# A decoder layer on eight cores: square roots on ACT with reciprocals on DVE, table sets loaded by hand, the first layernorm centred on ACT, POOL's product made to wait for the query weights

## The chip, the cores and the metric

The kernel runs on all 8 cores of one Trainium2 chip, one sequence of the batch on each core; the cores don't talk to each other. The time is that of the slowest core in device microseconds, the median over the runs. PE is the matrix engine (its clock has two levels, 1.2 and 2.4 GHz), DVE the vector engine, ACT the engine for activations, POOL the general one, SP the one that issues the DMAs. "PEld" are PE's weight loads.

## What is computed

A decoder layer with the layernorm behind each part, for x of (8, 128, 256):

```
x  = layernorm(x + attention(x))          # causal, 16 heads of 16, K and V through latents of 64
x  = layernorm(x + cross(x, ctx, mask))   # 16 heads of 8, written in (channel, time) of 128 x 256
y  = square(relu(x @ up)) @ down + (x @ expert) * (sum of the two largest of x @ gate)
ln = (y - mean) / sqrt(var + 1e-5) * gamma + beta
x  = layernorm(x + ln)
```

So there are four layernorms and four roots 1 / sqrt(var + eps), each for 128 rows: number 0 behind the attention, 1 behind the cross-attention, 2 inside the feed-forward, 3 at the end.

## The kernel before

All inputs of a core are loaded once by SP at the start; the result leaves with one DMA. The rest is one long program for each engine, with the order written out by hand and semaphores between the engines. Every engine takes its instructions in order.

PE does the projections, scores, transposes and sums. Where it would wait, `warm(n)` (L345) fills the time with n matmuls of ones, which compute nothing that is used. DVE takes row maxima, reciprocals of the softmax sums, and the layernorm statistics. ACT takes the exps and many copies from PSUM, all with functions of one table set; its table load is put in automatically ahead of its first activation. POOL multiplies by masks and takes the power.

A layernorm goes so. `variance(k, y)` (L710) on DVE takes `bn_stats` and `bn_aggr`, which give mean and variance in `moments`, and adds epsilon into `var_eps`. `rstd_of(k)` (L276) on POOL raises `var_eps` to the power -0.5 into `rstd`. `normal` (L715) on DVE subtracts the mean and multiplies by `rstd`.

Number 0 is split: DVE centres Y1 (PSUM) into `x1_mid` (L799), and multiplies the query weights of the cross-attention by the root into `wq2` (L803), so that PE can multiply `x1_mid` with `wq2` (L562) with the root applied to the weights' rows. That works since in the layer's cross-attention the 128 rows of x are the channels. POOL multiplies `x1_mid` by the root into `x1` (L320), which is added as the residual much later (L589), and then puts the pieces of v2 in their places (L329). Ahead of L562 PE runs `warm(40)`.

Number 1: DVE centres into `x2_mid` (L823); PE turns it (L610) behind `warm(22)`; ACT and DVE copy one half each of the turned tile; the root comes in later through `scale` (its square, L825) and through POOL's `x2` (L336). Between them and the end: `relu` on ACT, `hid` on DVE, the products L618, L624 and L632. `route` (DVE, L837) is the sum of the two largest gates times `scale`; `moe` (ACT, L697) takes it as its scale.

Numbers 2 and 3 are at the end, one behind the other: statistics of `y3`, then `g3` = (y3 - mean) * gamma, `y4` = g3 * root + `x2_beta` (L850), statistics of `y4`, and `res`.

Of the kernel before, what the change touches and what calls it, by code (L numbers as in the profile page):

```python
# [27 lines left out]
ALU = mybir.AluOpType  # L28
ACT = mybir.ActivationFunctionType
# [13 lines left out]
P = 128  # L43
# [59 lines left out]
def build(nc, consts, front, wq, kv_up, row, cross, out_proj, expert, up, down, out):  # L103
    es = ExitStack()
    with es:
# [21 lines left out]
        ident_b = sb("ident_b", [P, P], BF16)  # L127
        causal_b = sb("causal_b", [P, P], BF16)
        ones_b = nc.const_aps.tensor(1.0, [P, P], BF16)
        neg_half = sb("neg_half", [P, 1])  # L130
        ident_f = c_sb[:, C_IDENT:C_IDENT + P]
        mask_t = row_sb[:, R_MASK:R_MASK + DIM]

# [11 lines left out]
        att1 = sb("att1", [P, DIM])  # L145
        att1_t = sb("att1_t", [P, KC, P])
        xo = sb("xo", [P, DIM])
        x1_mid = sb("x1_mid", [P, DIM])
        x1 = sb("x1", [P, DIM])
        wq2 = sb("wq2", [P, 2 * UNIT, STRIP])  # L150
        wk2 = sb("wk2", [P, 2 * UNIT, STRIP])
# [31 lines left out]
        stats = sb("stats", [P, 4, 6])  # L183
        y3_stats = sb("y3_stats", [P, KC, 6])
        moments = sb("moments", [P, 4, 2])
        var_eps = sb("var_eps", [P, 4])
        rstd = sb("rstd", [P, 4])


# [37 lines left out]
        raw1_ready, raw1_t_mm = sem("raw1_ready"), sem("raw1_t_mm")  # L227
        att1_ready, att1_t_mm, att1_t_ready = sem("att1_ready"), sem("att1_t_mm"), sem("att1_t_ready")
        y1_mm, xo_ready, x1_ready = sem("y1_mm"), sem("xo_ready"), sem("x1_ready")
        x1_mid_ready, wq2_ready, x2_mid_ready, scale_ready = sem("x1_mid_ready"), sem("wq2_ready"), sem("x2_mid_ready"), sem("scale_ready")  # L230
        var_ready, rstd_ready = sem("var_ready"), sem("rstd_ready")
        masks_ready, nmax2_cleared, wk2_cleared, wq2_cleared, wk2_ready = (
            sem("masks_ready"), sem("nmax2_cleared"), sem("wk2_cleared"), sem("wq2_cleared"), sem("wk2_ready"))
        k2_mm, v2_mm, k2_ready, k2_row_ready = sem("k2_mm"), sem("v2_mm"), sem("k2_ready"), sem("k2_row_ready")
# [31 lines left out]
        def _(pool):  # L266
# [6 lines left out]
                ins.then_inc(pool_chain, 1)  # L273
                pool.wait_ge(pool_chain, steps)

            def rstd_of(k):  # L276
                pool.wait_ge(var_ready, k + 1)
                nc.gpsimd.tensor_tensor(rstd[:, k:k + 1], var_eps[:, k:k + 1], neg_half[:, :], ALU.pow).then_inc(rstd_ready, 1)  # L278
                pool.wait_ge(rstd_ready, k + 1)

            link(nc.gpsimd.memset(neg_half[:, :], -0.5))
            nc.gpsimd.memset(v1[:, :, :], 1.0).then_inc(v1_ones, 1)
            pool.wait_ge(v1_ones, 1)
            nc.gpsimd.memset(wk2[:, :, :], 0.0).then_inc(wk2_cleared, 1)
# [29 lines left out]
            for g in range(GROUPS):  # L314
                pool.wait_ge(k2_ready, g // 2 + 1)
                nc.gpsimd.tensor_tensor(k2_row[:, g, :], k2[:, g // 2, :], mask_k[:, g % 2, :], ALU.mult).then_inc(k2_row_ready, 1)  # L316
                pool.wait_ge(k2_row_ready, g + 1)
            rstd_of(0)
            pool.wait_ge(x1_mid_ready, 1)
            nc.gpsimd.tensor_tensor(x1[:, :], x1_mid[:, :], rstd[:, 0:1].broadcast_to([P, DIM]), ALU.mult).then_inc(x1_ready, 1)  # L320
            pool.wait_ge(x1_ready, 1)

            pool.wait_ge(v2_raw_ready, 1)
# [1 line left out]
            for c in range(KC):  # L325
                heads = v2_raw[:, c, :].rearrange("s (r j p d) -> s r j p d", p=2, j=UNIT, d=HEAD2)
                for half in range(2):
                    for r in range(2):
# [2 lines left out]
                            cross_sb[:, X_MASK + c:X_MASK + c + 1].unsqueeze(2).broadcast_to([P, UNIT, HEAD2]), ALU.mult).then_inc(v2_ready, 1)  # L331
                        pieces += 1
                        pool.wait_ge(v2_ready, pieces)
            rstd_of(1)
            pool.wait_ge(x2_mid_ready, 1)
            nc.gpsimd.tensor_tensor(x2[:, :], x2_mid[:, :], rstd[:, 1:2].broadcast_to([P, DIM]), ALU.mult).then_inc(x2_ready, 1)  # L336
            pool.wait_ge(x2_ready, 1)
            nc.gpsimd.tensor_tensor(x2_beta[:, :], x2[:, :], row_sb[:, R_BETA:R_BETA + DIM], ALU.add).then_inc(x2_beta_ready, 1)
            pool.wait_ge(x2_beta_ready, 1)
            rstd_of(2)  # L340
            rstd_of(3)

        @block.tensor
        def _(pe):
# [209 lines left out]
            project1(0)  # L554
            turn_att1(1)
            project1(1)
            warm(40)

            pe.wait_ge(x1_mid_ready, 1)
            pe.wait_ge(wq2_ready, 1)  # L560
            for r in range(2):
                nc.tensor.matmul(Q2_MM[r][:, 0:DIM], wq2[:, r * UNIT:(r + 1) * UNIT, :].rearrange("c j w -> c (j w)"), x1_mid[:, :],  # L562
                                 start=True, stop=True).then_inc(q2_mm, 1)
            warm(8, V)
            pe.wait_ge(q2_ready, 1)
# [69 lines left out]
        @block.scalar  # L635
        def _(act):
            def copy(dst, src, scale=1.0):
                return nc.scalar.activation(dst, src, ACT.Copy, scale=scale)

            def exp1(u):  # L640

                act.wait_ge(nmax1_ready, u + 1)
                for j in range(UNIT):
                    h = UNIT * u + j
                    ins = nc.scalar.activation(e1[:, u, j, :], S1[u][:, j * P:(j + 1) * P], ACT.Exp, bias=nmax1[:, h:h + 1])  # L645
                ins.then_inc(e1_ready, 1)

            def sums1(u):
                act.wait_ge(pv1_mm, u + 1)
                copy(raw1[:, u, :], (M, V)[u % 2][:, 0:P]).then_inc(raw1_ready, 1)  # L650

            def turned_att1(c):
                act.wait_ge(att1_t_mm, c + 1)
                copy(att1_t[:, c, :], ATT1_T[c]).then_inc(att1_t_ready, 1)

            def exp2(n):
                act.wait_ge(t2_mm, WEIGHTED.index(n) + 1)
                nc.scalar.activation(p2[:, n, :, :].rearrange("p c t -> p (c t)"), T2_HOME[n][0], ACT.Exp).then_inc(p2_ready, 1)  # L658

            act.wait_ge(lat_mm, 1)  # L660
            copy(lat[:, :], M[:, 0:P]).then_inc(lat_ready, 1)
            act.wait_ge(k1_mm, 1)
            copy(k1[:, :, :].rearrange("p c k -> p (c k)"), T[1][:, 0:DIM], HEAD1 ** -0.5).then_inc(k1_ready, 1)
            act.wait_ge(wq_in, 16)
            act.wait_ge(q1_mm, 2)
            nc.scalar.activation(q1_flat[:, :], Q1_LATE, ACT.Identity, bias=wq_sb[:, Q_BIAS + 1:Q_BIAS + 2]).then_inc(q1_flat_ready, 1)  # L666
            act.wait_ge(v1_mm, 1)
            act.wait_ge(v1_ones, 1)
            copy(v1[:, :, 0:HEAD1], M[:, 0:DIM].rearrange("p (h d) -> p h d", h=HEADS)).then_inc(v1_ready, 1)
            exp1(0)  # L670
# [12 lines left out]
            for n in WEIGHTED[0:HEADS - 1]:
                exp2(n)
            act.wait_ge(t2_mm, HEADS)
            for c in range(KC):
                nc.scalar.activation(p2[:, HEADS - 1, c, :], T2_HOME[HEADS - 1][0][:, c * DIM:(c + 1) * DIM], ACT.Exp).then_inc(p2_ready, 1)
            act.wait_ge(pv2_mm, 2)
            copy(raw2[:, 1, :], SUMS2[1]).then_inc(raw2_last, 1)
            act.wait_ge(x2_t_mm, 1)  # L690
            copy(x2_t[:, 0, :], X2_T[0]).then_inc(x2_t_ready, 1)
            for n in range(FFN_PIECES):
                act.wait_ge(up_mm, n + 1)
                nc.scalar.activation(relu[:, 2 * n:2 * n + 2, :].rearrange("p f k -> p (f k)"), UP[n], ACT.Relu).then_inc(relu_ready, 1)  # L694
            act.wait_ge(expert_mm, 1)
            act.wait_ge(route_ready, 1)
            nc.scalar.activation(moe[:, :], S[0][:, 0:DIM], ACT.Copy, scale=route[:, 0:1]).then_inc(moe_ready, 1)  # L697

        @block.vector
        def _(dve):  # L700
# [8 lines left out]

            def variance(k, y):  # L710
                link(nc.vector.bn_stats(stats[:, k, :], y))
                link(nc.vector.bn_aggr(moments[:, k, :], stats[:, k, :]))
                nc.vector.tensor_scalar(var_eps[:, k:k + 1], moments[:, k, 1:2], EPS, None, ALU.add).then_inc(var_ready, 1)  # L713

            def normal(k, dst, y):  # L715
                dve.wait_ge(rstd_ready, k + 1)
                return nc.vector.tensor_scalar(dst, y, moments[:, k, 0:1], rstd[:, k:k + 1], ALU.subtract, ALU.mult)

            def queries1(u):
# [66 lines left out]
            for half in range(2):  # L786
# [9 lines left out]
            dve.wait_ge(y1_mm, 1)  # L796
            variance(0, Y1)

            nc.vector.tensor_scalar(x1_mid[:, :], Y1, moments[:, 0, 0:1], None, ALU.subtract).then_inc(x1_mid_ready, 1)  # L799
            dve.wait_ge(rstd_ready, 1)  # L800
            dve.wait_ge(wq2_cleared, 1)
            dve.wait_ge(cross_in, 16)
            nc.vector.tensor_scalar(wq2[:, :, 0:BASE], cross_sb[:, X_WQ:X_WQ + SEQ].rearrange("c (s w) -> c s w", w=BASE), rstd[:, 0:1], None,  # L803
                                    ALU.mult).then_inc(wq2_ready, 1)

            for r in range(2):
                dve.wait_ge(q2_mm, r + 1)
# [13 lines left out]
            variance(1, M[:, 0:DIM])  # L821

            nc.vector.tensor_scalar(x2_mid[:, :], M[:, 0:DIM], moments[:, 1, 0:1], None, ALU.subtract).then_inc(x2_mid_ready, 1)  # L823
            dve.wait_ge(rstd_ready, 2)
            nc.vector.tensor_tensor(scale[:, :], rstd[:, 1:2], rstd[:, 1:2], ALU.mult).then_inc(scale_ready, 1)  # L825
            dve.wait_ge(x2_t_mm, 2)
            nc.vector.tensor_copy(x2_t[:, 1, :], X2_T[1]).then_inc(x2_t_late, 1)
# [11 lines left out]
            for half in range(KC):  # L839
# [1 line left out]
                dve.wait_ge(down_mm, half + 1)  # L841
                link(nc.vector.scalar_tensor_tensor(y3[:, columns], DOWN[half], scale[:, 0:1], moe[:, columns], ALU.mult, ALU.add))
                link(nc.vector.bn_stats(y3_stats[:, half, :], y3[:, columns]))
            link(nc.vector.bn_aggr(moments[:, 2, :], y3_stats[:, :, :]))
            nc.vector.tensor_scalar(var_eps[:, 2:3], moments[:, 2, 1:2], EPS, None, ALU.add).then_inc(var_ready, 1)
            link(nc.vector.scalar_tensor_tensor(g3[:, :], y3[:, :], moments[:, 2, 0:1], row_sb[:, R_GAMMA:R_GAMMA + DIM],
                                                ALU.subtract, ALU.mult))
            dve.wait_ge(rstd_ready, 3)
            dve.wait_ge(x2_beta_ready, 1)
            link(nc.vector.scalar_tensor_tensor(y4[:, :], g3[:, :], rstd[:, 2:3], x2_beta[:, :], ALU.mult, ALU.add))  # L850
            variance(3, y4[:, :])
            normal(3, res[:, :], y4[:, :]).then_inc(res_ready, 1)


# [50 lines left out]
```

## Time and profile before

| | |
|---|---|
| median of 3 runs | 66.27 us (66.2 to 66.32) |
| the profiled execution | 66.78 us, of which the span, from the first to the last instruction of the slowest core, is 64.7 |
| spans of the eight cores | 63.5 to 64.7 us |
| busy share of the span | PE 83%, PEld 65%, DVE 52%, ACT 32%, POOL 25% |
| chain that ended last | PE 67%, DVE 12%, DMA 8%, issue 3%, ACT 1%, POOL 1% |

The shares of the chain say which engine's work ended last at each moment, followed back from the last instruction. PE's share holds the warming matmuls (121 of them, 9.7 us busy in all).

### The profile page before, as it was taken

To read this page: it belongs to the slowest core of one execution; us is meant where nothing else is said; L and a number is where in the kernel's file an instruction comes from. 1 tells how busy PE (TensorE), PEld (TensorE's weight loads), DVE (VectorE), ACT (ScalarE), POOL (GpSimd) and SP (SyncE) were. 2 spreads that over 40 slices of the span, in tenths; PEclk is the share of its full clock that TensorE was granted. 3 is DMA by queue.
4 is the path that set the end of the run, shared out by engine and by line. 5 is a ranking of instruction groups with operands and counts; after the bars stand their busy time and mean duration, and the time that the engine had idled before them with its cause. 6 is when DMAs were issued, how large, how long until landed. Compare 5 with 4: busy or idle time off the path is not lost.

```text
span 64.7 us, 1361 instructions; the slowest of 8 cores (63.5 to 64.7 us)
## 1 busy us (share of the span) xinstructions
PE 53.7 (83%) x537; PEld 41.8 (65%) x537; DVE 33.5 (52%) x80; ACT 20.8 (32%) x53; POOL 16.2 (25%) x37
## 2 busy tenths in 40 slices
PE   5989939999998799999998999999499999980000
PEld 5968619998755597965765663655298999970000
DVE  0000296489963174399999892024355245127720
ACT  5201600997742100000093379790201242200000
POOL 5880292040296057500000000000008300003030
PEclk9999999999999999999999999999999999999955
DMA  0897897999960000000000000000000000000002
GB/s 0 189 274 127 227 305 139 252 335 304 352 245 30 0 0 10 0 0 0 0 5 0 0 0 10 0 0 0 0 10 0 0 0 0 5 0 0 0 0 81
DMA packets 1590, 4.69 MB, mean 73 GB/s; under 512 B 176, under 2 KB 560, under 8 KB 1328
## 3 DMA queue, kind: packets, MB, share of 16 engines
q1 hardware_dynamic: 1584, 4.61, 25.7%
q8 instruction: 4, 0.07, 0.4%
q14 instruction: 2, 0.02, 0.1%
HBM read 4.48 MB, written 0.13 MB: 71 GB/s over the span
## 4 chain that ended last, share of the span: by engine, by line
PE 67%; DVE 12%; DMA 8%; issue 3%; SPq 2%; ACT 1%; POOL 1%; POOLq 0%; DVEq 0%
DMA c_sb<-in_consts 8%; PE T L348 6%; PE T L618 6%; PE T L430 5%; DVE nmax L748 4%; PE D L430 3%; PE D L363 3%; PE T L471 3%; PE D L471 3%; PE T L439 3%; PE V L632 3%; PE D L632 3%; PE T L363 3%; PE T L372 3%; PE T L409 2%
## 5 line engine op out<-in xcount | busy, mean ns | idle before, releaser
L278 POOL TENSOR_TENSOR rstd<-var_eps,neg_half 128x1 f32<-128x1 f32 x4 | 2.3, 576 | 34.5 <-DVE var_eps L713 25.9
L348 PE MATMUL T<-const-bfloat16-1.0 128*128 128x128 bf16 x121 | 9.7, 240 | 0.8 <-PEq L899 0.8
L348 PEld LDWEIGHTS T<-const-bfloat16-1.0 128*128 128x128 bf16 x121 | 8.7, 110 | 2.0 <-issue 1.8
L439 PE MATMUL T<-q_row,k_row 32*128 32x256 f32 x32 | 6.6, 397 | 0.0
L430 PE MATMUL T<-k_row,q 32*128 32x256 f32 x36 | 6.5, 394 | 0.0
L748 DVE TENSOR_REDUCE nmax<-T 128x2 f32<-128x512 f32 x9 | 5.8, 682 | 0.0
L658 ACT ACTIVATE p<-T 128x512 f32<-128x512 f32 x7 | 4.2, 596 | 2.8 <-PE D L439 2.0
L430 PE MATMUL D<-k_row,q 32*128 32x256 f32 x20 | 4.5, 397 | 0.3 <-issue 0.3
L658 ACT ACTIVATE p<-V 128x512 f32<-128x512 f32 x2 | 1.2, 608 | 10.8 <-PE V L439 10.8
L430 PEld LDWEIGHTS T<-k_row,q 32*128 32x128 f32 x36 | 4.1, 184 | 0.6 <-issue 0.5
L439 PEld LDWEIGHTS T<-q_row,k_row 32*128 32x128 f32 x32 | 4.1, 184 | 0.4 <-DVE q_row L754 0.4
L771 DVE CAST ident_b<-c_sb 128x128 bf16<-128x128 f32 x1 | 0.2, 226 | 7.6 <-DMA c_sb<-in_consts 7.6
L748 DVE TENSOR_REDUCE nmax<-D 128x2 f32<-128x512 f32 x5 | 3.4, 685 | 1.4 <-PE D L430 1.1
L316 POOL TENSOR_TENSOR k_row<-k,mask_k 128x256 f32<-128x256 f32 x4 | 2.9, 726 | 3.7 <-ACT k L677 3.5
L618 PE MATMUL T<-x_t,up_sb 128*128 128x128 f32 x32 | 3.8, 278 | 0.0
L618 PEld LDWEIGHTS T<-x_t,up_sb 128*128 128x128 f32 x32 | 3.6, 192 | 0.1
L439 PE MATMUL D<-q_row,k_row 32*128 32x256 f32 x16 | 3.4, 398 | 0.0
L430 PEld LDWEIGHTS D<-k_row,q 32*128 32x128 f32 x20 | 2.7, 184 | 1.0 <-issue 0.8
L645 ACT ACTIVATE e<-D,nmax 128x128 f32<-128x128 f32 x8 | 2.2, 368 | 3.4 <-DVE nmax L728 3.4
L831 DVE TENSOR_TENSOR hid<-relu 128x256 f32<-128x256 f32 x4 | 1.7, 426 | 2.9 <-ACT relu L694 2.9
L300 POOL TENSOR_TENSOR q<-q_flat,wq_sb 128x512 f32<-128x512 f32 x2 | 2.1, 1070 | 2.7 <-ACT q_flat L666 2.6
L733 DVE COPY e_t<-T 128x512 f32<-128x512 f32 x4 | 2.7, 682 | 0.0
(150 smaller groups left out, 114.9 us busy)
## 6 DMA issues: line engine op xcount, KB each, us to landing
up_sb<-in_up SPq DMA_DIRECT2D x1, 1024.0 KB, 14.4
down_sb<-in_down SPq DMA_DIRECT2D x1, 1024.0 KB, 15.1
row_sb<-in_row SPq DMA_DIRECT2D x1, 576.0 KB, 9.5
op_sb<-in_out_proj SPq DMA_DIRECT2D x1, 384.0 KB, 7.4
cross_sb<-in_cross SPq DMA_DIRECT2D x1, 323.0 KB, 6.5
expert_sb<-in_expert SPq DMA_DIRECT2D x1, 264.0 KB, 14.4
wq_sb<-in_wq SPq DMA_DIRECT2D x1, 261.0 KB, 3.4
front_sb<-in_front SPq DMA_DIRECT2D x1, 256.0 KB, 3.3
```

What stands on the lines that cost most here:

```text
L278: nc.gpsimd.tensor_tensor(rstd[:, k:k + 1], var_eps[:, k:k + 1], neg_half[:, :], ALU.pow).then_inc(rstd_ready, 1)
L316: nc.gpsimd.tensor_tensor(k2_row[:, g, :], k2[:, g // 2, :], mask_k[:, g % 2, :], ALU.mult).then_inc(k2_row_ready, 1)
L348: nc.tensor.matmul(to[:, 0:P], ones_b, ones_b, start=True, stop=True)
L363: mm = nc.tensor.matmul(S1[u][:, j * P:(j + 1) * P], q1[:, u, j, :], k1[:, u * UNIT // TILE1, :], start=False, stop=(j == UNIT - 1), skip_ ...
L430: mm = nc.tensor.matmul(S2_HOME[n][0][:, c * DIM:(c + 1) * DIM], q2[rows, g // 2, c * P:(c + 1) * P], k2_row[rows, g, :], start=True, stop ...
L439: mm = nc.tensor.matmul(T2_HOME[n][0][:, c * DIM:(c + 1) * DIM], k2_row[rows, g, c * P:(c + 1) * P], q2_row[rows, g, :], start=True, stop= ...
L471: mm = nc.tensor.matmul(SUMS2[g // 2][STRIP * j:STRIP * (j + 1), :], v2[:, c, n, :], p2[:, n, c, :], start=(g % 2 == 0 and c == 0), stop=( ...
L618: mm = nc.tensor.matmul(UP[f // 2][:, f % 2 * P:(f % 2 + 1) * P], up_sb[:, c, f * P:(f + 1) * P], x2_t[:, c, :], start=(c == 0), stop=(c = ...
L632: mm = nc.tensor.matmul(DOWN[half], hid[:, f, :], down_sb[:, f, half * P:(half + 1) * P], start=(f == 0), stop=(f == IC - 1))
L658: nc.scalar.activation(p2[:, n, :, :].rearrange("p c t -> p (c t)"), T2_HOME[n][0], ACT.Exp).then_inc(p2_ready, 1)
L733: nc.vector.tensor_copy(e1_t[:, u, :, :].rearrange("p j k -> p (j k)"), T[0][:, (u % 2) * BANK:(u % 2 + 1) * BANK]).then_inc(e1_t_ready, 1)
L748: nc.vector.reduce_max(nmax2[:, g, :, STRIP * j + MAX_AT + g % 2], S2_HOME[n][0].rearrange("p (c s) -> p c s", c=KC), axis=AX.X, negate=Tr ...
```

## The change

The power on POOL is replaced by a square root on ACT (`deviation`, with epsilon as its bias) and a reciprocal on DVE (`root`); the add of epsilon on DVE goes. Since the square root lies in another table set than the exp, the four table loads are written by hand: exp at the start, sqrt behind the attention's last copy, exp behind `x1_neg`, sqrt behind the last exp of the cross-attention. The centring of number 0 goes to ACT as mean - y (`x1_neg`, the sign turned), and the query weights and `x1` are multiplied by -1 as well, in the same operations. POOL's `x1` waits for `wq2_ready`. `warm(40)` becomes `warm(26)`.

```
-            def rstd_of(k):
-                pool.wait_ge(var_ready, k + 1)
-                nc.gpsimd.tensor_tensor(rstd[:, k:k + 1], var_eps[:, k:k + 1], neg_half[:, :], ALU.pow).then_inc(rstd_ready, 1)
-                pool.wait_ge(rstd_ready, k + 1)
-
-            link(nc.gpsimd.memset(neg_half[:, :], -0.5))
+            nc.gpsimd.memset(eps[:, :], EPS).then_inc(eps_set, 1)
+            pool.wait_ge(eps_set, 1)
...
-            rstd_of(0)
-            pool.wait_ge(x1_mid_ready, 1)
-            nc.gpsimd.tensor_tensor(x1[:, :], x1_mid[:, :], rstd[:, 0:1].broadcast_to([P, DIM]), ALU.mult).then_inc(x1_ready, 1)
+            pool.wait_ge(wq2_ready, 1)
+            pool.wait_ge(x1_neg_ready, 1)
+            nc.gpsimd.tensor_scalar(x1[:, :], x1_neg[:, :], rstd[:, 0:1], -1.0, ALU.mult, ALU.mult).then_inc(x1_ready, 1)
...
-            rstd_of(1)
+            pool.wait_ge(rstd_ready, 2)
...
-            rstd_of(2)
-            rstd_of(3)
...
-            warm(40)
-
-            pe.wait_ge(x1_mid_ready, 1)
+            warm(26)
+
+            pe.wait_ge(x1_neg_ready, 1)
             pe.wait_ge(wq2_ready, 1)
             for r in range(2):
-                nc.tensor.matmul(Q2_MM[r][:, 0:DIM], wq2[:, r * UNIT:(r + 1) * UNIT, :].rearrange("c j w -> c (j w)"), x1_mid[:, :],
+                nc.tensor.matmul(Q2_MM[r][:, 0:DIM], wq2[:, r * UNIT:(r + 1) * UNIT, :].rearrange("c j w -> c (j w)"), x1_neg[:, :],
...
+            def deviation(k):
+
+                act.wait_ge(moments_ready, k + 1)
+                nc.scalar.activation(sd[:, k:k + 1], moments[:, k, 1:2], ACT.Sqrt, bias=eps[:, 0:1]).then_inc(sd_ready, 1)
+
+            nc.scalar.preload_act_table_set("exp_and_others")
             act.wait_ge(lat_mm, 1)
...
             turned_att1(1)
+            nc.scalar.preload_act_table_set("sqrt_and_others")
+            act.wait_ge(eps_set, 1)
+            deviation(0)
+            nc.scalar.activation(x1_neg[:, :], Y1, ACT.Identity, bias=moments[:, 0, 0:1], scale=-1.0).then_inc(x1_neg_ready, 1)
+            nc.scalar.preload_act_table_set("exp_and_others")
             for n in WEIGHTED[0:HEADS - 1]:
                 exp2(n)
             act.wait_ge(t2_mm, HEADS)
             for c in range(KC):
                 nc.scalar.activation(p2[:, HEADS - 1, c, :], T2_HOME[HEADS - 1][0][:, c * DIM:(c + 1) * DIM], ACT.Exp).then_inc(p2_ready, 1)
+            nc.scalar.preload_act_table_set("sqrt_and_others")
             act.wait_ge(pv2_mm, 2)
             copy(raw2[:, 1, :], SUMS2[1]).then_inc(raw2_last, 1)
+            deviation(1)
...
             nc.scalar.activation(moe[:, :], S[0][:, 0:DIM], ACT.Copy, scale=route[:, 0:1]).then_inc(moe_ready, 1)
+            deviation(2)
+            deviation(3)
...
-                link(nc.vector.bn_aggr(moments[:, k, :], stats[:, k, :]))
-                nc.vector.tensor_scalar(var_eps[:, k:k + 1], moments[:, k, 1:2], EPS, None, ALU.add).then_inc(var_ready, 1)
+                nc.vector.bn_aggr(moments[:, k, :], stats[:, k, :]).then_inc(moments_ready, 1)
+                dve.wait_ge(moments_ready, k + 1)
+
+            def root(k):
+                dve.wait_ge(sd_ready, k + 1)
+                nc.vector.reciprocal(rstd[:, k:k + 1], sd[:, k:k + 1]).then_inc(rstd_ready, 1)
+                dve.wait_ge(rstd_ready, k + 1)
...
-            nc.vector.tensor_scalar(x1_mid[:, :], Y1, moments[:, 0, 0:1], None, ALU.subtract).then_inc(x1_mid_ready, 1)
-            dve.wait_ge(rstd_ready, 1)
+            root(0)
             dve.wait_ge(wq2_cleared, 1)
             dve.wait_ge(cross_in, 16)
-            nc.vector.tensor_scalar(wq2[:, :, 0:BASE], cross_sb[:, X_WQ:X_WQ + SEQ].rearrange("c (s w) -> c s w", w=BASE), rstd[:, 0:1], None,
-                                    ALU.mult).then_inc(wq2_ready, 1)
+            nc.vector.tensor_scalar(wq2[:, :, 0:BASE], cross_sb[:, X_WQ:X_WQ + SEQ].rearrange("c (s w) -> c s w", w=BASE), rstd[:, 0:1], -1.0,
+                                    ALU.mult, ALU.mult).then_inc(wq2_ready, 1)
...
             nc.vector.tensor_scalar(x2_mid[:, :], M[:, 0:DIM], moments[:, 1, 0:1], None, ALU.subtract).then_inc(x2_mid_ready, 1)
-            dve.wait_ge(rstd_ready, 2)
+            root(1)
```

For number 2 `root(2)` stands behind `g3` and ahead of the wait for `x2_beta`; for number 3 `root(3)` stands ahead of `normal`. Number 2's add of epsilon (L845) goes too.

## Rows read from the trace of the kernel before

**Rows 1.** Chain that ended last, first layernorm: start us, length us, what

```profile
22.30 2.35 PE T L348 x40
24.65 0.14 issue
```

**Rows 2.** Timeline of DVE, first layernorm: start us, length us, instruction, idle before

```profile
22.80 0.18 DVE L712 BATCH_NORM_AGGREGATE moments<-stats 128x2 f32<-128x6 f32 x1
23.02 0.15 DVE L713 TENSOR_SCALAR var_eps<-moments 128x1 f32<-128x1 f32 x1
23.09 0.47 DVE L799 TENSOR_SCALAR x_mid<-T,moments 128x256 f32<-128x256 f32 x1
23.90 0.74 DVE L803 TENSOR_SCALAR wq<-cross_sb,rstd 128x128 f32<-128x128 f32 x1 [0.34 <-POOL rstd L278]
```

**Rows 3.** Timeline of POOL, first head products and first layernorm

```profile
7.64 2.22 POOL L300 TENSOR_TENSOR q<-q_flat,wq_sb 128x512 f32<-128x512 f32 x2 [2.63 <-ACT q_flat L666]
...
23.32 0.55 POOL L278 TENSOR_TENSOR rstd<-var_eps,neg_half 128x1 f32<-128x1 f32 x1 [2.75 <-DVE var_eps L713]
23.95 0.61 POOL L320 TENSOR_TENSOR x<-x_mid,rstd 128x256 f32<-128x256 f32 x1
```

**Rows 4.** Chain that ended last, second layernorm

```profile
47.63 1.29 PE T L348 x22
48.92 0.03 issue
```

**Rows 5.** Timeline of DVE, from the second layernorm to the end

```profile
48.42 0.47 DVE L823 TENSOR_SCALAR x_mid<-M,moments 128x256 f32<-128x256 f32 x1
...
54.62 0.22 DVE L837 SCALAR_TENSOR_TENSOR route<-top,scale 128x1 f32<-128x1 f32 x1
...
58.77 0.21 DVE L844 BATCH_NORM_AGGREGATE moments<-y_stats 128x2 f32<-128x12 f32 x1
...
60.05 0.49 DVE L850 SCALAR_TENSOR_TENSOR y<-g,rstd,x_beta 128x256 f32<-128x256 f32 x1 [0.50 <-DVE g L846]
...
61.03 0.18 DVE L712 BATCH_NORM_AGGREGATE moments<-stats 128x2 f32<-128x6 f32 x1
...
62.13 0.41 DVE L717 TENSOR_SCALAR res<-y,moments,rstd 128x256 f32<-128x256 f32 x1 [0.73 <-POOL rstd L278]
```

**Rows 6.** Timeline of ACT, from its table load to its last instruction

```profile
0.73 1.28 ACT L638 ACT_TABLE_LOAD   x1 [0.73 <-PEq L899]
...
21.27 0.28 ACT L638 ACTIVATE att_t<-T 128x128 f32<-128x128 f32 x1 [0.90 <-PE T L404]
32.34 0.60 ACT L658 ACTIVATE p<-V 128x512 f32<-128x512 f32 x1 [10.80 <-PE V L439]
...
43.02 0.68 ACT L687 ACTIVATE p<-T 128x256 f32<-128x256 f32 x2
45.35 0.38 ACT L638 ACTIVATE raw<-D 128x256 f32<-128x256 f32 x1 [1.65 <-PE D L471]
...
54.94 0.47 ACT L697 ACTIVATE moe<-D,route 128x256 f32<-128x256 f32 x1 [1.03 <-DVE route L837]
```

**Rows 7.** Groups of ACT by shape: count, busy us, mean ns, idle before

```profile
L645 ACT ACTIVATE e<-D,nmax 128x128 f32<-128x128 f32 x8 | 2.2, 368 | 3.4 <-DVE nmax L728 3.4
...
L677 ACT ACTIVATE k<-D,cross_sb 128x256 f32<-128x256 f32 x2 | 0.8, 472 | 0.0
```

**Rows 8.** Timeline of DVE, start and attention

```profile
7.61 0.23 DVE L771 CAST ident_b<-c_sb 128x128 bf16<-128x128 f32 x1 [7.61 <-DMA c_sb<-in_consts]
7.75 1.07 DVE L772 CAST causal_b<-c_sb 128x128 bf16<-128x128 f32 x1
...
15.69 0.40 DVE L785 TENSOR_SCALAR mask_q<-row_sb,c_sb 128x256 f32<-128x256 f32 x1
...
18.89 0.21 DVE L741 RECIPROCAL rden<-D 128x8 f32<-128x8 f32 x1 [0.54 <-PE D L398]
```

**Rows 9.** One stretch: length, busy us of PE, PEld, DVE, ACT, POOL, clock, DMA

```profile
22.30:24.79 2.49, 2.35 (x41) 2.21 (x38) 1.90 (x5) 0.00 (x0) 1.32 (x3) 1.00 0.00 0
```

More of the change, by code:

```diff
@@ L129, in build @@
         ones_b = nc.const_aps.tensor(1.0, [P, P], BF16)
-        neg_half = sb("neg_half", [P, 1])
+        eps = sb("eps", [P, 1])
         ident_f = c_sb[:, C_IDENT:C_IDENT + P]
@@ L147, in build @@
         xo = sb("xo", [P, DIM])
-        x1_mid = sb("x1_mid", [P, DIM])
+        x1_neg = sb("x1_neg", [P, DIM])
         x1 = sb("x1", [P, DIM])
@@ L185, in build @@
         moments = sb("moments", [P, 4, 2])
-        var_eps = sb("var_eps", [P, 4])
+        sd = sb("sd", [P, 4])
         rstd = sb("rstd", [P, 4])
@@ L229, in build @@
         y1_mm, xo_ready, x1_ready = sem("y1_mm"), sem("xo_ready"), sem("x1_ready")
-        x1_mid_ready, wq2_ready, x2_mid_ready, scale_ready = sem("x1_mid_ready"), sem("wq2_ready"), sem("x2_mid_ready"), sem("scale_ready")
-        var_ready, rstd_ready = sem("var_ready"), sem("rstd_ready")
+        x1_neg_ready, wq2_ready, x2_mid_ready, scale_ready = sem("x1_neg_ready"), sem("wq2_ready"), sem("x2_mid_ready"), sem("scale_ready")
+        moments_ready, sd_ready, rstd_ready = sem("moments_ready"), sem("sd_ready"), sem("rstd_ready")
+        eps_set = sem("eps_set")
         masks_ready, nmax2_cleared, wk2_cleared, wq2_cleared, wk2_ready = (
@@ L711, in variance @@
                 link(nc.vector.bn_stats(stats[:, k, :], y))
-                link(nc.vector.bn_aggr(moments[:, k, :], stats[:, k, :]))
-                nc.vector.tensor_scalar(var_eps[:, k:k + 1], moments[:, k, 1:2], EPS, None, ALU.add).then_inc(var_ready, 1)
+                nc.vector.bn_aggr(moments[:, k, :], stats[:, k, :]).then_inc(moments_ready, 1)
[4 more added lines that the diff above has]
+                dve.wait_ge(rstd_ready, k + 1)
             def normal(k, dst, y):
-                dve.wait_ge(rstd_ready, k + 1)
                 return nc.vector.tensor_scalar(dst, y, moments[:, k, 0:1], rstd[:, k:k + 1], ALU.subtract, ALU.mult)
@@ L843, in _ @@
                 link(nc.vector.bn_stats(y3_stats[:, half, :], y3[:, columns]))
-            link(nc.vector.bn_aggr(moments[:, 2, :], y3_stats[:, :, :]))
-            nc.vector.tensor_scalar(var_eps[:, 2:3], moments[:, 2, 1:2], EPS, None, ALU.add).then_inc(var_ready, 1)
+            nc.vector.bn_aggr(moments[:, 2, :], y3_stats[:, :, :]).then_inc(moments_ready, 1)
+            dve.wait_ge(moments_ready, 3)
             link(nc.vector.scalar_tensor_tensor(g3[:, :], y3[:, :], moments[:, 2, 0:1], row_sb[:, R_GAMMA:R_GAMMA + DIM],
                                                 ALU.subtract, ALU.mult))
-            dve.wait_ge(rstd_ready, 3)
+            root(2)
             dve.wait_ge(x2_beta_ready, 1)
@@ L851, in _ @@
             variance(3, y4[:, :])
+            root(3)
             normal(3, res[:, :], y4[:, :]).then_inc(res_ready, 1)
```

## The prediction

> **What bounds the kernel now.** I read the chain that ended last first, in order of time. Around the first layernorm it says: PE's second product into Y1 ends at 22.30, then come 40 warming matmuls on PE to 24.65, 0.14 in which PE takes up what is behind them, and at 24.79 the query product of the cross-attention [rows 1]. So there the fill itself ends last. The timeline of DVE shows what it covers: the moments end at 22.98, the variance plus epsilon at 23.17, the centring runs beside them, and the scaled query weights `wq2` run from 23.90 to 24.64, in time for the fill's end by 0.01 only [rows 1, 2]. Both must go if anything is to come sooner. Between 23.17 and 23.90 lies POOL's power, 23.32 to 23.87, and its way there and back [rows 3].
>
> Around the second layernorm it is the fill too: 22 matmuls from 47.63 to 48.92, 0.03 of issue, then the turn of `x2_mid` [rows 4]; `x2_mid` is ready at 48.89 [rows 5]. The root of that layernorm is on no path that ends last: it is wanted by POOL's `x2` and for the scale of `route` at 54.62 [rows 5]. Behind the last product there is no PE work, and the chain goes through DVE and POOL one by one: the third and the fourth root are waited for in full, 0.50 ahead of `y4` and 0.73 ahead of `res` [rows 5]. ACT has nothing between 21.55 and 32.34, nothing between 43.70 and 45.35, and nothing at all behind `moe` at 55.41 [rows 6]. That is where the loads and roots are put.
>
> **The first layernorm, part by part.** Off the path go the add of epsilon and the power. On it come ACT's square root and DVE's reciprocal.
> The square root is 128x1 with a pointer bias. No such row exists. ACT with a pointer bias takes 368 ns for 128 elements and 472 for 256 (copies of `k2`) [rows 7]: 0.81 ns an element, so about 0.26 for one. Bounds: 0.15 (the shortest DVE row of that width) and 0.37. I take 0.27. The way from DVE to ACT: `route` ends at 54.84, `moe` starts at 54.94, so at most 0.10 [rows 5, 6]; the way from POOL to DVE is 23.87 to 23.90, so 0.03 [rows 2, 3]. I take 0.05 there and 0.03 back. The reciprocal of 128x8 takes 0.21 [rows 8]; 128x1 adds take 0.15 [rows 2]; I take 0.16.
> So: moments 22.98, root 23.03 to 23.30, reciprocal 23.33 to 23.49, `wq2` from 23.52.
>
> `wq2` takes 0.74 now although it writes 128 elements, while a `tensor_scalar` on 256 between the same memories takes 0.40 [rows 2, 8]. POOL's `x1` product runs from 23.95 to 24.56, inside it, and `wq2` ends 0.08 behind that product [rows 3]. The start shows the same thing: the cast of the identity takes 0.23, the cast of the same shape behind it 1.07, from 7.75 to 8.82, while POOL's first head product runs, which by half of its row ends at 8.75 [rows 3, 8]. I read both as DVE held until POOL is done. With POOL kept waiting for `wq2`, the price is between 0.23 (that cast) and 0.40; I take 0.30. `wq2` ends at 23.82, at 23.92 by the upper bound. POOL's `x1` then starts within 0.1 of where it does now, so the pieces of v2 behind it end as now; what they and `x1` feed, the weighted sums, comes behind the exps, which begin at 32.34 only [rows 6]. The extra multiplication by -1 in the two operations is in the same pass and I cost it at nothing.
>
> `x1_neg` is an ACT Identity with a pointer bias, 128x256 from PSUM: the `k2` row's 0.47 [rows 7]. It follows the root at 23.2 to 23.3 and ends at 23.7 to 23.8, beside DVE's reciprocal and `wq2`. It is just hidden: without that cover each tenth by which ACT is later than `wq2` is a tenth of the time. The exp load behind it has until 32.34 [rows 6].
>
> The fill: 40 matmuls take 2.35, so 0.059 each, and 26 end at 22.30 + 1.53 = 23.83; with the same 0.14 the query product starts at 23.97 [rows 1]. The operands are there at 23.82 to 23.92 and would release it by 23.97 as well. Gain 24.79 - 23.97 = 0.82. I take 0.80. Were `wq2` still 0.74 long, it would end at 24.26 and the product start near 24.31 to 24.41: gain about 0.43.
>
> **The loads.** A table load takes 1.28 [rows 6]. The one at the start stays where the automatic one was. The sqrt load can start when `att1_t` ends at 21.55 and ends at 22.83, 0.20 ahead of the first root. The last sqrt load starts behind the last exp at 43.70 and ends at 44.98, 0.37 ahead of the copy of `raw2` at 45.35 [rows 6]. So both cost nothing, by the length of the row alone. What this trace can't show is whether ACT takes work right at the end of that row: the only load is followed by 2.8 us of waiting. Below: nothing is gained by a load. Above: an unseen tail as long as the load again, 1.28.
> On this the Trainium skill, "ScalarE: Activation LUTs", section "What ACT_TABLE_LOAD costs", speaks against the change: it has the load at about 1283 ns, as the row does, and adds a DRAIN of about 1380 ns for every switch of set, 2.66 in all. By that figure the first root would wait until 24.21 and the copy of `raw2` until 46.36.
>
> **The second layernorm.** `x2_mid` loses the add ahead of it and comes 0.07 sooner, but the fill still ends at 48.92: 0.00 to 0.03, I take nothing. ACT's second root is queued ahead of the first `x2_t` copy; it runs from about 48.36 to 48.63, the copy waits for PE until 49.28, so the root is hidden. The reciprocal follows `x2_mid` on DVE (48.85 to 49.0), `scale` behind it, both ahead of the second copy of `x2_t` at 49.42.
>
> **The end.** Third root: moments end at 58.98; ACT is done by 59.30; `g3`, which ends at 59.55 now (`y4` starts at 60.05 behind 0.50 of idle), ends at 59.48, since the add that delays it by 0.07, as it does `x1_mid` (23.09 instead of 23.02), is gone; so `g3` is what ends last; reciprocal 59.51 to 59.67; `y4` at 59.71 where it is 60.05 [rows 2, 5]. Gain 0.34 (0.29 if the reciprocal takes 0.21).
> Fourth: moments to `res` is 61.21 to 62.13 = 0.92 now [rows 5]. After: 0.05 + 0.27 + 0.03 + 0.16 + 0.04 = 0.55. Gain 0.37; by the bounds of hop, root and reciprocal 0.17 to 0.50.
>
> **Sum.** 0.80 + 0 + 0.34 + 0.37 = 1.51. Between 24.8 and 58 everything hangs on PE, DVE and ACT in fixed order with all inputs landed, so the 0.80 is kept. The profiled execution took 66.78 with a span of 64.7 and would be 65.27; the median of the runs is 66.27, so 66.27 - 1.51 = 64.76.
>
> **Rivals.**
> (a) The load has a tail and the change loses. With 1.28 on each: the first root starts at 24.11 instead of 23.03, 1.08 later, so the query product is at 25.05, a loss of 0.26 where 0.80 was gained; `raw2`'s copy comes at 46.26, 0.91 late. The end still gives 0.71. Net +0.46: 66.7. It decides from a tail of about 1.05 on (0.85 lost in the first place, 0.68 in the second, against 1.51). For it: the tight slacks of 0.20 and 0.37. Against it: no row shows a tail.
> (b) POOL is not what stretches `wq2` (or `x1_neg` comes late instead, ACT's work being longer from a fresh load): gain 0.43 at the query product, sum 1.14, 65.1. Against it: two rows of two operations, each ending about 0.1 behind POOL's.
> (c) A short tail, 0.3 to 0.7, or a root nearer 0.5: 0.1 to 0.5 lost at the first product, up to 0.33 at `raw2`, 0.2 at the end: 65.0 to 65.9.
> (d) The clock. In the stretch of the fill PE is granted 2.4 GHz throughout (1.00), with 2.35 us of matmuls in 2.49 [rows 9]; the fill gets 14 matmuls shorter and the wait behind it stays 0.14. If ACT is late, PE idles for up to 1.1 there. I give this no term of its own.
>
> **How the numbers follow.** The forecast as worked out 0.70, (b) 0.08, (c) 0.10, (a) 0.12. The predicted time is the forecast's, 64.76. The range 64.4 to 65.4 takes in the bounds of the root, hop and reciprocal (64.5 to 65.0), (b), and half of (c); it leaves out (a) and the rest of (c). A measurement of this kernel tells 0.2% from no change, 0.13 us. Faster: 0.70 + 0.08 + nearly all of (c) + a little of (a) with a shorter tail = 0.87; same 0.03; slower 0.10.
>
> **What the profile after would show.** The sqrt load at about 21.6 and the first root at 23.0, not 24.1 or later; `wq2` at about 0.3 and not 0.74, with POOL's `x1` behind it; the query product 1.67 behind the end of Y1, where it is 2.49 now; the copy of `raw2` still right behind PE; `y4` 0.72 behind the third moments (1.07 now) and `res` 0.55 behind the fourth (0.92 now). An ACT that starts nothing for a microsecond behind a load would make the prediction wrong.

## The result, and the profile after

The changed kernel takes 64.64 us (median of 4 runs, 64.55 to 64.92) against 66.29 us for the kernel before on the same chip: a ratio of 0.972, with an interval of 0.967 to 0.978. The forecast was 64.76, range 64.4 to 65.4, faster. In some executions one core is delayed as a whole; the comparisons leave them out.

The time is that of the slowest core, and the cores reach the first layernorm at different moments, before and after the change: the statistics of Y1 start at 21.10 to 22.34 in the profile before (mean 21.50) and at 21.18 to 21.79 in the one after (mean 21.47). From that start to the start of `res`, six of eight cores need 39.79 to 39.81 before (the other two 40.05), and seven of eight 38.44 or 38.45 after (the other 38.67). So the change is worth 1.36 us of its own (39.80 less 38.44, the middle values). The medians differ by more, 1.65; in the profiled executions the slowest core also happened to start later before the change (22.34) than after it (21.79). I use this stretch, called **the stretch** below, and count from the start of the statistics of Y1, on an undisturbed core. `res` starts at 39.80 before and at 38.44 after.

| part | before | after | gain | predicted |
|---|---|---|---|---|
| statistics of Y1 to query product | 2.45 | 1.76 | 0.69 | 0.80 |
| second layernorm (end of y2 to third moments) | 11.35 | 11.29 | 0.06 | 0 |
| third moments to `y4` | 1.07 | 0.75 | 0.32 | 0.34 |
| fourth moments to `res` | 0.92 | 0.63 | 0.29 | 0.37 |
| sum | | | 1.36 | 1.51 |

The chain after, first layernorm (start us, length us, what), answers to [rows 1]:

```profile
21.79 0.44 DVE stats L721
22.23 0.02 issue
22.25 0.19 DVE moments L722
22.45 0.02 issue
22.47 0.02 ACTq L657
22.48 0.04 issue
22.53 0.30 ACT sd L658
22.83 0.03 issue
22.86 0.02 DVEq L726
22.88 0.04 issue
22.92 0.17 DVE rstd L727
23.10 0.02 issue
23.12 0.30 DVE wq L816
23.42 0.14 issue
23.55 1.10 PE T L557 x4
```

PE's second product into Y1 ends at 21.76, ahead of the first of these lines. Every step up to the query product is now DVE's or ACT's; the filling matmuls aren't in it. Two things stand out against the prediction: here each hop between ACT and DVE has a part of the queue in it (ACTq, DVEq) and takes 0.10, and the 0.14 ahead of the query product, which I had put behind the fill, is still there although PE is waiting.

ACT's timeline after answers to [rows 6]:

```profile
21.01 1.28 ACT L684 ACT_TABLE_LOAD   x1
22.53 0.29 ACT L658 ACTIVATE sd<-moments,eps 128x1 f32<-128x1 f32 x1 [0.23 <-DVE moments L722]
22.73 0.45 ACT L687 ACTIVATE x_neg<-T,moments 128x256 f32<-128x256 f32 x1
23.20 1.28 ACT L688 ACT_TABLE_LOAD   x1
...
42.48 1.28 ACT L694 ACT_TABLE_LOAD   x1
44.12 0.38 ACT L633 ACTIVATE raw<-D 128x256 f32<-128x256 f32 x1 [0.35 <-PE D L466]
...
59.63 0.29 ACT L658 ACTIVATE sd<-moments,eps 128x1 f32<-128x1 f32 x1 [1.62 <-DVE moments L722]
```

Both sqrt loads lie in idle time: the first starts right behind the last copy of the attention (ends at 21.00) and ends at 22.29, and the root waits for DVE's moments (22.43); the second ends at 43.76, and the copy of `raw2` waits for PE. The exp load starts 0.02 behind the end of `x1_neg` (23.18), so no further wait stands ahead of a load behind busy work either. The square root takes 0.29 (0.27 assumed), `x1_neg` 0.45.

DVE's and POOL's timelines, first layernorm, answer to [rows 2, 3]:

```profile
23.12 0.28 DVE L816 TENSOR_SCALAR wq<-cross_sb,rstd 128x128 f32<-128x128 f32 x1
```

```profile
23.57 0.48 POOL L317 TENSOR_SCALAR x<-x_neg,rstd 128x256 f32<-128x256 f32 x1 [3.57 <-DVE wq L816]
```

`wq2` takes 0.28 instead of 0.74; POOL's product is behind it, and `x1_neg` (to 23.18) is ready well ahead of `wq2`'s end. DVE at the end answers to [rows 5]:

```profile
57.48 0.21 DVE L857 BATCH_NORM_AGGREGATE moments<-y_stats 128x2 f32<-128x12 f32 x1
57.72 0.48 DVE L859 SCALAR_TENSOR_TENSOR g<-y,moments,row_sb 128x256 f32<-128x256 f32 x1
58.24 0.16 DVE L727 RECIPROCAL rstd<-sd 128x1 f32<-128x1 f32 x1
58.44 0.48 DVE L863 SCALAR_TENSOR_TENSOR y<-g,rstd,x_beta 128x256 f32<-128x256 f32 x1
...
59.42 0.18 DVE L722 BATCH_NORM_AGGREGATE moments<-stats 128x2 f32<-128x6 f32 x1
60.03 0.17 DVE L727 RECIPROCAL rstd<-sd 128x1 f32<-128x1 f32 x1 [0.43 <-ACT sd L658]
60.23 0.41 DVE L731 TENSOR_SCALAR res<-y,moments,rstd 128x256 f32<-128x256 f32 x1
```

The third reciprocal starts 0.04 behind `g3`, the root is no longer waited for; the fourth waits 0.43, where `res` waited 0.73 before.

### The profile page after: what moved, and what is told of

The parts are those of the page before. It is cut to its first block, busy times and chain, and to the rows that moved or that the text cites. A ratio compares the mean times of both kernels' runs of the same rounds, so it can differ in the third digit from the quotient of the medians.

```text
span 62.8 us, 1336 instructions; the slowest of 8 cores (62.2 to 62.8 us)
## 1 busy us (share of the span) xinstructions
PE 53.7 (86%) x523; PEld 42.1 (67%) x523; DVE 31.9 (51%) x79; ACT 26.2 (42%) x61; POOL 13.7 (22%) x33
## 4 chain that ended last, share of the span: by engine, by line
PE 79%; DVE 12%; ACT 3%; issue 2%; DVEq 0%; ACTq 0%
PE T L343 9%; PE T L613 6%; PE T L425 5%; DVE nmax L762 4%; PE D L425 3%; PE T L466 3%; PE D L466 3%; PE T L434 3%; PE V L627 3%; PE D L627 3%; PE T L358 3%; PE D L358 3%; PE T L367 3%; PE T L404 2%; PE M L495 2%
## 5 line engine op out<-in xcount | busy, mean ns | idle before, releaser
L343 PEld LDWEIGHTS T<-const-bfloat16-1.0 128*128 128x128 bf16 x107 | 8.2, 113 | 2.1 <-issue 1.8
L333 POOL TENSOR_TENSOR x<-x_mid,rstd 128x256 f32<-128x256 f32 x1 | 0.6, 612 | 21.2 <-DVE rstd L727 21.2
L658 ACT ACTIVATE sd<-moments,eps 128x1 f32<-128x1 f32 x4 | 1.2, 295 | 8.1 <-DVE moments L722 4.5
```

Source lines behind the costliest of these rows:

```text
L343: nc.tensor.matmul(to[:, 0:P], ones_b, ones_b, start=True, stop=True)
```

## The experiments

**1. Is `wq2` short because POOL is held?** The kernel of before with two edits:

```
             rstd_of(0)
+            pool.wait_ge(wq2_ready, 1)
             pool.wait_ge(x1_mid_ready, 1)
...
-            warm(40)
+            warm(26)
```

> The kernel of before with two edits only: POOL's x1 product waits for wq2, and 26 warming matmuls instead of 40. The power stays on POOL, the centring on DVE, no table set is switched. Theory (POOL's product stretches wq2): wq2 takes 0.28 to 0.30 instead of 0.74, the query product starts at about 2.0 counted from the start of the statistics instead of 2.45, res at 39.35 instead of 39.80. Rival (wq2 is shorter in the changed kernel for its own sake): wq2 keeps 0.74 and nothing is gained.

DVE, core 1:

```profile
21.51 0.43 DVE L712 BATCH_NORM_STATS2 stats<-T 128x6 f32<-128x256 f32 x1 [1.60 <-PE T L410]
...
23.07 0.29 DVE L804 TENSOR_SCALAR wq<-cross_sb,rstd 128x128 f32<-128x128 f32 x1 [0.34 <-POOL rstd L278]
```

`wq2` takes 0.29, the query product starts at 2.00, `res` at 39.34: 0.45 less. Ratio to before 0.992 (0.989 to 0.995). So a third of the whole gain is POOL's product out of `wq2`'s way, with nothing changed in the roots.

**2. Does the fill end last, as I read the chain?** The changed kernel with `warm(40)`:

> The changed kernel with 40 warming matmuls again ahead of the query product instead of 26. The prediction took the fill as what ends last in the kernel of before, and the 0.14 behind it as PE's own. If so, the fill ends at 2.32 counted from the start of the statistics, the query product starts at 2.46, res at 39.14, 0.70 later than in the changed kernel. Rival (the 0.14 was the way from DVE's wq2 to PE, and the fill needs no such gap): the query product starts at 2.33 to 2.35, res at 39.0 to 39.05, 0.6 later.

Timeline of PE, core 0, where the statistics start at 21.50:

```profile
23.42 0.40 PE L343 MATMUL T<-const-bfloat16-1.0 128*128 128x128 bf16 x4
...
23.65 0.43 PE L557 MATMUL T<-x_neg,wq 128*128 128x256 f32 x1
```

The filling rows run to 23.82, and the query product starts at 23.65, before they end. It starts at 2.15, earlier than both readings said. The filling matmuls start 0.059 apart and each row is 0.22 long; the product starts 0.05 behind the start of the last of them (23.60), not behind its end. Ratio to before 0.979 (0.975 to 0.982); `res` at 38.80 on three cores (39.04 to 39.05 on five, of which more at the end).

**3. The same in the kernel of before:** POOL waits for `wq2`, the fill keeps its 40.

> The kernel of before with POOL's x1 product waiting for wq2, and nothing else: the fill keeps its 40 matmuls. Counted from the start of the statistics of Y1, wq2 will end near 1.86. As the prediction read the chain (the fill ends last, at 2.32, and 0.14 comes on top) nothing is gained: the query product stays at 2.45, res at 39.80. Rival, from the run with 40 matmuls in the changed kernel, where the query product started at 2.15 (the next matmul starts one beat of 0.06 behind the start of the last filling one): wq2's 1.86 plus 0.15 is 2.01, the fill lets go at 2.15, the query product starts at 2.15, res at 39.5.

PE, core 0, where the statistics start at 22.07:

```profile
24.22 0.43 PE L563 MATMUL T<-x_mid,wq 128*128 128x256 f32 x1
```

`wq2` ends at 1.85 to 1.86, and the query product starts at 2.15 to 2.16 on all eight cores, `res` at 39.48 (39.47 to 39.48 on six, 39.72 and 39.74 on two). So in the kernel of before the fill let PE go at 2.15 and 0.30 could be had without touching it: `wq2` ended last there, at 2.30, and 0.15 is its way to PE.

**4. Does a table load have a tail?** The first sqrt load moved behind the wait for the moments:

```
+            act.wait_ge(moments_ready, 1)
             nc.scalar.preload_act_table_set("sqrt_and_others")
```

> The changed kernel with the first sqrt table load put behind the wait for the moments, so that it is not hidden. No tail: from the end of the moments 0.1 of way, 1.28 of load, then the root at once or within 0.1: the root starts 1.4 to 1.5 behind the moments instead of 0.10, and the kernel is 1.3 to 1.4 longer. With the tail of 1.38 (2.66 in all for a switch): the root starts 2.75 behind the moments, and the kernel is 2.65 longer.

ACT, core 0:

```profile
21.67 1.28 ACT L685 ACT_TABLE_LOAD   x1 [1.46 <-DVE moments L723]
22.96 0.29 ACT L658 ACTIVATE sd<-moments,eps 128x1 f32<-128x1 f32 x1
```

The load starts 0.03 behind the moments (21.64) and the root starts 0.01 behind the load. There is no tail. The query product starts at 2.99, `res` at 39.67: 1.23 longer than the change, since 0.03 + 1.28 + 0.01 stand between the moments and the root in place of the hop of 0.10 (I had expected 1.3 to 1.4). Ratio to before 0.991 (0.986 to 0.996): even a load in full view leaves this kernel no slower than before.

**5. Is the added wait on POOL needed?** The changed kernel, POOL waits for the root alone:

```
-            pool.wait_ge(wq2_ready, 1)
+            pool.wait_ge(rstd_ready, 1)
```

> The changed kernel, but POOL's x1 product waits for the root only and no longer for the query weights. Times here count from the start of the statistics of Y1: in the changed kernel x1_neg ends at 1.39, wq2 runs from 1.33 to 1.61, the query product starts at 1.76, and res starts at 38.44. Theory (a POOL product that is running holds DVE's wq2): the product starts at about 1.5 and lasts 0.5, and if wq2 is still held by one that starts behind it, wq2 ends near 2.1, the query product starts near 2.2, res near 38.9, and the time is 0.45 longer. Second theory (whichever starts first goes through): wq2 starts 0.17 ahead of POOL, stays at 0.28, and nothing changes, 38.44. Third (wq2 got shorter for another reason than POOL): nothing changes either, but then the kernel of before with POOL held shows no gain.

`wq2` 0.29, the product at 1.77, `res` at 38.45: nothing changes. Ratio 0.974 (0.971 to 0.977), where the change itself has 0.972. POOL's product starts at 1.60, 0.03 ahead of `wq2`'s end, so this run shows that the wait buys nothing here, not why.

**6. Does the centring on ACT buy anything?**

```
+            nc.vector.tensor_scalar(x1_neg[:, :], Y1, moments[:, 0, 0:1], -1.0, ALU.subtract, ALU.mult)
             root(0)
```

and ACT's `x1_neg` goes.

> The changed kernel with x1_neg made by DVE again, ahead of the reciprocal, instead of by ACT behind the square root. First theory (the centring on ACT takes 0.47 off the path): the reciprocal comes 0.4 later, the query product at about 2.1 to 2.2 instead of 1.77, res at 38.85. Rival (DVE waits for the root anyhow, from 0.65 to 1.13 counted from the start of the statistics, and the centring just fits into that wait): the reciprocal starts at 1.13 to 1.20, the query product at 1.77 to 1.84, res at 38.44 to 38.50, no difference in the time.

DVE, core 0:

```profile
22.38 0.18 DVE L721 BATCH_NORM_AGGREGATE moments<-stats 128x2 f32<-128x6 f32 x1
22.60 0.48 DVE L812 TENSOR_SCALAR x_neg<-T,moments 128x256 f32<-128x256 f32 x1
23.00 0.15 DVE L726 RECIPROCAL rstd<-sd 128x1 f32<-128x1 f32 x1
23.19 0.29 DVE L816 TENSOR_SCALAR wq<-cross_sb,rstd 128x128 f32<-128x128 f32 x1
```

The centring fits into DVE's wait for the square root, and the reciprocal starts 0.44 behind the moments, sooner than the 0.49 of the change. `wq2` starts at 1.28 instead of 1.33, `res` at 38.39: 0.05 better than the change. This rests on the stretch alone, 38.38 to 38.40 on six cores (38.60 and 38.61 on two). The gain is in the hop: the reciprocal starts 0.05 behind the end of the square root instead of 0.10, with the centring now between its two waits (see experiment 9).

**7. When does a POOL product hold `wq2`?** With the centring on DVE `x1_neg` is early, and POOL can be let loose in the middle of `wq2`, or ahead of it. First POOL waits for the root alone:

> The kernel before this one in the list, with POOL's x1 product waiting for the root instead of for wq2. Now x1_neg is early, so POOL may start about 0.13 to 0.17 behind the end of the reciprocal, that is 0.1 behind the start of wq2 and in the middle of it (in the run where POOL was not held and ACT centred, it started only 0.03 ahead of wq2's end, so that run could not tell). If a POOL product holds a wq2 that has already begun, wq2 takes 0.6 to 0.7 and the query product is 0.3 to 0.4 later. If the first to start goes through, wq2 stays at 0.29 and POOL's product is the one that gets longer or starts later.

```profile
22.73 0.29 DVE L816 TENSOR_SCALAR wq<-cross_sb,rstd 128x128 f32<-128x128 f32 x1
```

```profile
22.87 0.49 POOL L317 TENSOR_SCALAR x<-x_neg,rstd 128x256 f32<-128x256 f32 x1 [3.18 <-DVE rstd L726]
```

POOL starts 0.14 behind `wq2` and neither is longer. `res` at 38.38. Then two small DVE adds put ahead of `wq2`:

```
+            for i in range(2):
+                link(nc.vector.tensor_scalar(delay[:, i:i + 1], moments[:, 0, 0:1], 1.0, None, ALU.add))
```

> The kernel with the centring on DVE and POOL released by the root, plus two small DVE adds of 128x1 between the reciprocal and wq2 that nothing uses. They put wq2 about 0.38 later, at 1.6 to 1.65 counted from the start of the statistics of Y1, behind the start of POOL's product at 1.41. Theory (whichever begins first holds the other): wq2 is held until POOL's product ends at 1.9, and ends at 1.98 to 2.0 instead of 1.93: rather 0.35 long than 0.29, and longer the earlier it starts. Rival (POOL held wq2 in the kernel of before only because its product was of another kind, with two tensors as inputs): wq2 stays at 0.29 whatever POOL does.

```profile
22.97 0.32 DVE L819 TENSOR_SCALAR wq<-cross_sb,rstd 128x128 f32<-128x128 f32 x1
```

```profile
22.73 0.48 POOL L318 TENSOR_SCALAR x<-x_neg,rstd 128x256 f32<-128x256 f32 x1 [3.19 <-DVE rstd L727]
```

`wq2` ends at 23.29, 0.08 behind POOL's end at 23.21, which is the same 0.08 as in [rows 2, 3]. But 0.32 against 0.29 is a small sign: the two overlapped by 0.24 only. Together with experiment 1 it speaks for a lock by order; it doesn't prove one against the other kind of POOL product (two tensors as inputs in the kernel of before, one tensor here), and no run tells the two apart.

**8. Is the gain at the end all from the roots?** The changed kernel with the last two roots back on POOL:

```
-            deviation(2)
-            deviation(3)
...
-            root(2)
+            dve.wait_ge(rstd_ready, 3)
...
-            root(3)
+            dve.wait_ge(rstd_ready, 4)
```

with `var_eps` and the power as in the kernel of before.

> The changed kernel with the roots of the third and the fourth layernorm back on POOL (power, and the add of epsilon on DVE), the first two as in the change. If the gains add up: the moments to y4 take 1.07 again instead of 0.75, the moments to res 0.92 instead of 0.63, in all 0.61 longer, res at 39.05 counted from the start of the statistics of Y1, and the query product stays at 1.77. If part of the gain at the end comes from something else (POOL idle, the clock), less than 0.61 comes back.

Third moments to `y4` 1.09, fourth moments to `res` 0.92, `res` at 39.07 to 39.08 on seven cores, so 0.63 comes back. Ratio 0.988 (0.981 to 0.995). The parts add up.

**9. What are the hops of 0.10 and 0.14?** In the code, each of them has two waits in a row ahead of the instruction: for epsilon and the moments on ACT, for the moments and the square root on DVE, for `x1_neg` and `wq2` on PE. First PE alone:

```
-            warm(26)
-            pe.wait_ge(x1_neg_ready, 1)
+            warm(24)
+            pe.wait_ge(x1_neg_ready, 1)
+            warm(2)
             pe.wait_ge(wq2_ready, 1)
```

> The changed kernel; PE waits for x1_neg between the 24th and the 25th filling matmul instead of right ahead of the query product, so that the product has one wait, for wq2, ahead of it. Theory (two waits in a row cost the second time 0.1: 0.14 to 0.15 from wq2's end to the product on every core, where a product with one wait ahead of it starts 0.04 behind DVE): the query product starts at 1.66 to 1.68 instead of 1.77, res at 38.34. Rival (wq2's results come in 0.1 behind the end of its row): 1.77 and 38.44 as before.

```profile
23.18 0.29 DVE L816 TENSOR_SCALAR wq<-cross_sb,rstd 128x128 f32<-128x128 f32 x1
```

```profile
23.52 1.13 PE L557 MATMUL T<-x_neg,wq 128*128 128x256 f32 x4
```

From `wq2`'s end to the product it is 0.05 instead of 0.15. The product is 0.03 longer from its earlier start, so of the 0.09 the stretch keeps 0.06: `res` at 38.38.

Then all three places; in `variance` DVE's wait for the moments stays for number 1 only, and ACT's wait for epsilon goes ahead of the load:

```
+            act.wait_ge(eps_set, 1)
             nc.scalar.preload_act_table_set("sqrt_and_others")
-            act.wait_ge(eps_set, 1)
...
                 nc.vector.bn_aggr(moments[:, k, :], stats[:, k, :]).then_inc(moments_ready, 1)
-                dve.wait_ge(moments_ready, k + 1)
+                if k == 1:
+                    dve.wait_ge(moments_ready, k + 1)
```

> The kernel with one wait on PE ahead of the query product, and two more double waits taken apart: ACT waits for the memset of epsilon ahead of the table load instead of behind it, and DVE goes from the statistics straight to its wait for the square root (number 1 keeps its wait, since the centring follows it there). Nothing is left out of the computation. Theory: 0.08 less from the moments to the square root at the first layernorm, 0.05 to 0.06 less from the square root to the reciprocal at the first and at the fourth, 0.10 less at the query product: the product starts at 1.50 to 1.56, res at 38.1 to 38.2 counted from the start of the statistics, 0.25 to 0.35 less than the changed kernel. Rival: the hops are those of the engines and no less with one wait: 38.44.

```profile
21.86 0.18 DVE L722 BATCH_NORM_AGGREGATE moments<-stats 128x2 f32<-128x6 f32 x1
22.40 0.16 DVE L728 RECIPROCAL rstd<-sd 128x1 f32<-128x1 f32 x1 [0.36 <-ACT sd L658]
...
58.84 0.18 DVE L722 BATCH_NORM_AGGREGATE moments<-stats 128x2 f32<-128x6 f32 x1
59.38 0.16 DVE L728 RECIPROCAL rstd<-sd 128x1 f32<-128x1 f32 x1 [0.36 <-ACT sd L658]
59.58 0.41 DVE L732 TENSOR_SCALAR res<-y,moments,rstd 128x256 f32<-128x256 f32 x1
```

```profile
22.07 0.29 ACT L658 ACTIVATE sd<-moments,eps 128x1 f32<-128x1 f32 x1 [0.17 <-DVE moments L722]
```

The root starts 0.03 behind the moments (0.10 before), the reciprocal 0.04 behind the root (0.10), the query product is at 1.55, the fourth moments to `res` take 0.56, and `res` is at 38.19: 0.25 less than the change and 1.61 less than the kernel of before. It does the same work.

The changed kernel's own trace agrees. Its fourth root has one wait ahead of it and starts 0.03 behind the moments (59.60 to 59.63), its first has two and takes 0.10. It also shows that the order counts: `wq2` has three waits in a row ahead of it in the code, for the reciprocal and then for two things long done, and starts 0.04 behind the reciprocal; `y4` has two, the late one first, and starts 0.04 behind it too. So the price goes with a wait already met that stands ahead of the late one. Merely turning their order round was not run.

The change beside the kernel with single waits:

> The changed kernel as it is, on the same chip as the one with single waits, so that the two times can be compared: res at 38.44, and 0.25 to 0.35 us longer than the kernel with single waits if that theory holds, equal if not. Against the kernel of before, 1.36 less in the stretch from the statistics to res, and about as much in the time if the start of the cores is alike.

`res` at 38.44 to 38.46 again on four cores (38.67 on the other four). The ratios to before are 0.971 (0.964 to 0.978) with single waits and 0.978 (0.971 to 0.984) for the change. The intervals overlap, so the 0.25 is shown by the stretch; the times alone make it only likely.

## Why the prediction was right, and where it was off

**Direction, size, and the two big rivals.** Faster was right. Rival (a), the tail, is ruled out by experiment 4: 0.01 instead of 1.28. The page "ScalarE: Activation LUTs" of the Trainium skill, section "What ACT_TABLE_LOAD costs", agrees with the trace in the load itself (1.28) and not in the further 1380 ns for a switch of set: the measurement decides. Rival (b) is ruled out by experiment 1, and its other half by the trace: `x1_neg` ends at 1.39, `wq2` at 1.61. Of rival (c) neither part came: no short tail, and a root of 0.29. Rival (d), the clock: the granted clock is 1.00 from the end of Y1 to the query product after the change (1.79 us, 1.51 of them matmuls) and in all that follows up to the third moments; it stays 1.00 also in experiment 4, where PE is idle for about half of the 3.00 us from the start of the statistics.

**First layernorm, 0.80 predicted, 0.69 measured.** `wq2` at 0.28 was right (0.30), and so was what stretched it. The step that failed is "the fill itself ends last" in the reading of the kernel of before, and the 0.14 put on PE behind the fill. Experiments 2 and 3 put in its place: the fill let go at 2.15, `wq2` ended last at 2.30, and the 0.15 is the way from DVE to PE with two waits in a row. I took the fill's modelled end, 0.01 behind `wq2`'s, for a cause. The size came out nearly right since the prediction had worked out the way through `wq2` too, beside the fill, and got the same 23.97 by it. From the moments to the query product its terms make 0.99 (a gain of 0.82, of which 0.80 was taken), and 1.12 was measured. The terms that were mis-sized are the hops: 0.05 and 0.03 assumed, 0.10 and 0.10 measured. The 0.10 from `route` to `moe` that stood as the upper bound [rows 5, 6] has such a pair of waits ahead of it too, the late one second. The root's 0.02 more and `wq2`'s 0.02 less cancel. The way to PE took the 0.15 that the sum had there, but the sum had it for another reason.

**Second layernorm, 0 predicted, 0.06 measured.** The same misreading: `x2_mid`, 0.07 sooner, and not the fill, released the turn. On all eight cores the turn starts 0.05 to 0.07 behind the end of `x2_mid`, before and after, while the fill there is the same 22 matmuls. This is read from the traces; no experiment changed that fill.

**Third, 0.34 against 0.32:** right by its steps; `g3` ends last, the root is hidden. **Fourth, 0.37 against 0.29:** the step that was mis-sized is the hop from ACT to DVE, 0.10 where 0.03 was assumed. The root and the reciprocal took 0.03 more between them, and the hop from DVE to ACT 0.03 where 0.05 was assumed.

**The median.** 64.76 predicted, 64.64 measured. The stretch alone would give 66.29 - 1.36 = 64.93. The other 0.29 is not in the stretch. The starts of the slowest cores in the profiled executions differ by 0.55, while the means of all eight are alike (21.50 and 21.47); for the other executions there is no trace, so where their 0.29 lies stays open. That the median came within 0.12 of the forecast is luck in part: 0.15 too much was forecast for the stretch, and 0.29 came that nobody forecast.

**What in the change earns.** POOL out of `wq2`'s way 0.45; square root and reciprocal instead of add and power 0.23 at the first (`wq2` starts at 1.33 instead of 1.56), 0.32 and 0.29 at the last two; the add of epsilon out of `x2_mid`'s way 0.06. Of these, the 0.45 and the two at the end were tested by runs of their own; the 0.23 and the 0.06 are read from the rows. The centring on ACT earns nothing (experiment 6), the wait on POOL nothing once the root comes from DVE (experiment 5), and the shorter fill is only needed so as not to cost 0.36 (experiment 2).

## What to carry to other kernels

A chain of waits that shows filling matmuls up to the end and a small gap behind them doesn't say that the fill ended last: compare the start of the last one, plus one beat, with the end of the operand, and try a shorter fill. When a wait that is met early stands ahead of the late one, before an instruction on the path, put the early one somewhere else, or drop it where the other implies it: 0.06 to 0.10 each here. A table load was free here where it fitted into idle time, and cost its 1.28 and no more where it didn't.

## What the hardware showed unexpectedly

- Two waits in a row, the late one second, cost 0.06 to 0.07 on ACT and DVE and 0.09 to 0.10 on PE over one wait (experiment 9). With the late one first, the hop is 0.04, as with one wait.
- A filling matmul's row is 0.22 long; the next starts 0.06 behind its start, and a product that is ready 0.05 to 0.07 behind it (experiments 2 and 3).
- A DVE `tensor_scalar` that starts 0.05 ahead of a POOL product was held by it (0.74), one that starts 0.14 ahead was not (0.29). The one held began first by its row, so the start of the row alone doesn't decide; whether it is the moment or the kind of the POOL product, which differs too, is open.
- On up to five of the eight cores of a profiled execution the stretch is 0.21 to 0.27 longer, with both kernels and all variants but one. In the two kernels compared it builds up during the scores of the cross-attention; the cause is open.
